# Convolution taps folded into TensorE's weights, the last tokens kept on the partitions, and the attention's maxima ahead of its side products

**Profile.** The page is one execution under the profiler, slowest core; times in us unless marked ns, Lnnn a source line. Parts: engine busy times, 40 slices in busy tenths (PEclk is TensorE's granted clock), DMA queues, the critical chain, the costliest instruction groups (busy, mean ns, idle before and its releaser), DMA issues.

```text
span 565.3 us, 6943 instructions
## 1 busy us (share of the span) xinstructions
PE 436.7 (77%) x2365; PEld 260.8 (46%) x2365; DVE 441.0 (78%) x900; ACT 327.1 (58%) x497; POOL 264.1 (47%) x224
## 2 busy tenths in 40 slices
PE   0869989998899889999797996999895805622770
PEld 0655445554465445654364564566453602222660
DVE  4899878988978898998675876765665785997793
ACT  4675764565557556553854356355554444975564
POOL 7201988778677867561423475722222300006610
PEclk9989999999999999999898997999998956965695
DMA  8905000000010000212737525642422402000013
GB/s 240 363 5 186 1 1 0 2 1 0 0 39 0 1 0 2 37 59 91 149 70 124 93 64 99 120 100 61 98 62 61 97 1 37 1 0 0 1 39 111
DMA packets 84200, 34.19 MB, mean 60 GB/s; under 512 B 72640, under 2 KB 81985, under 8 KB 84164
## 3 DMA queue, kind: packets, MB, share of 16 engines
q1 hardware_dynamic: 84164, 33.74, 24.4%
HBM read 13.81 MB, written 2.10 MB: 28 GB/s over the span
## 4 chain that ended last, share of the span: by engine, by line
DVE 35%; PE 28%; ACT 15%; issue 11%; POOL 8%; DMA 2%; ACTq 0%; DVEq 0%; POOLq 0%
PE ps L1301 28%; DVE reg L815 15%; DVE reg L1077 3%; POOL reg L495 3%; ACT reg L699 2%; DVE stats L821 2%; POOL reg L455 2%; POOL reg L396 2%; DMA reg<-reg 2%; ACT reg L523 1%; ACT xres L795 1%; DVE xres L815 1%; ACT xres L615 1%; DVE reg L1223 1%; DVE reg L1245 1%
## 5 line engine op out<-in xcount | busy, mean ns | idle before, releaser
L1301 PE MATMUL ps<-reg 128*128 128x512 f16 (+2 forms) x880 | 199.3, 386 | 17.2 <-ACT reg L650 6.6
L1301 PEld LDWEIGHTS ps<-reg 128*128 128x128 f16 (+2 forms) x880 | 111.7, 129 | 103.3 <-ACT reg L667 9.2
L483 POOL TENSOR_TENSOR reg<-reg 128x1601 f16<-128x1601 f32 x16 | 51.9, 3241 | 110.7 <-ACT reg L705 110.7
L1301 PE MATMUL ps<-vals,reg 128*128 128x257 f16 (+1 forms) x624 | 79.9, 282 | 6.3 <-ACT reg L699 6.1
L1301 PE MATMUL ps<-keysT,reg 128*128 128x512 f16 (+2 forms) x320 | 69.6, 336 | 12.1 <-DVE xres L815 9.1
L699 ACT ACTIVATE reg<-ps,reg 128x512 f32<-128x512 f32 x64 | 32.8, 596 | 67.2 <-DVE reg L812 67.2
L1301 PEld LDWEIGHTS ps<-vals,reg 128*128 128x128 f16 (+1 forms) x624 | 60.6, 100 | 23.8 <-issue 10.5
L815 DVE SCALAR_TENSOR_TENSOR reg<-ps,ffc,reg 128x511 f32<-128x511 f32 (+2 forms) x56 | 45.2, 823 | 29.9 <-ACT reg L601 23.5
L424 POOL TENSOR_SCALAR reg<-reg 128x512 f32<-128x512 f32 x64 | 40.1, 627 | 55.6 <-ACT reg L650 51.3
L815 DVE SCALAR_TENSOR_TENSOR reg<-ps,reg 128x512 f32<-128x512 f32 x64 | 43.3, 678 | 20.2 <-issue 9.4
L1301 PE MATMUL ps<-reg,w1q 128*128 128x512 f16 (+1 forms) x160 | 35.2, 361 | 25.1 <-DMA reg<-reg 20.8
(11 more groups left out here) (165 smaller groups left out, 676.7 us busy)
## 6 DMA issues: line engine op xcount, KB each, us to landing
xres<-in_x SPq DMA_DIRECT2D x4, 512.0 KB, 5.3
out<-xres SPq DMA_DIRECT2D x4, 512.0 KB, 2.9
reg<-in_xw SPq DMA_DIRECT2D x1, 1280.0 KB, 7.5
xres<-in_ctx SPq DMA_DIRECT2D x1, 1152.0 KB
reg<-in_xT SPq DMA_DIRECT2D x2, 514.0 KB, 7.9
reg<-in_xT SPq DMA_DIRECT2D x2, 513.0 KB, 3.9
reg<-in_WkT SPq DMA_DIRECT2D x1, 1024.0 KB, 7.8
reg<-in_WvT SPq DMA_DIRECT2D x1, 1024.0 KB, 9.9
```

What stands on the lines that cost most here:

```text
L483: eng.tensor_tensor(p16[:, b, 1, 0:TK], p32[:, b], p16[:, b, 0, 0:TK], ALU.subtract).then_inc(S["p_lo"], 1)
L1301: return eng.matmul(out_, lhsT, rhs, start=start, stop=stop, skip_group_check=loose)
```

**Old kernel.**

| what | us |
|---|---|
| median of 3 runs (566.96 to 567.36) | 567.2 |
| the profiled execution's own time | 567.11 |
| its span | 565.3 |
| busy in the span: PE, DVE, ACT, POOL | 436.7, 441.0, 327.1, 264.1 |
| 277 to 427 (attention, 150 us): PE, DVE, ACT, POOL busy | 137.9, 97.0, 80.1, 63.5 |
| last weighed sum read by VectorE (start of the tail) | 447.5 |
| 456 to 566 (tail, 110 us): PE, DVE, ACT, POOL busy | 45.4, 83.4, 69.3, 22.2 |

**Computes.**

```python
x = _layernorm(x + attn(x))
x = _layernorm(x + xattn(x, ctx_768))
x = _layernorm(x + ffn(x))

def ffn(x, w1, conv_w, conv_b, w2):          # D_MODEL 256, D_HIDDEN 1024
    h = bit_linear(x, w1)
    h = depthwise_conv1d(h.transpose(0, 2, 1), conv_w, conv_b)   # 3 taps along the tokens
    h = jax.nn.silu(h.transpose(0, 2, 1))
    return bit_linear(h, w2)

def bit_linear(x, w):   # x rounded to 127 / max|x| steps per token, w to -1, 0, 1 times mean|w|
    return jnp.einsum('bsd,hd->bsh', act_quant(x), weight_quant(w))
```

**Change tried.**

- In the attention VectorE takes the maxima of tile n first and the side products of tile n-1 after them. The last side products are left until after the quantisation of the last chunk.
- The tap weights are loaded as rows, times the weight scale, split into two f16 parts and multiplied into the first layer's ternary weights: three matrices in two parts (`tap_products` on VectorE at tiles 10, 12, 14, `tap_high` on ScalarE at 9, 11, 13).
- Of chunk 2, four of the eight channel tiles are made with these weights, all three taps and both parts summed in PSUM (18 products of 512 columns for a tile); ScalarE reads PSUM through SiLU with the bias. The other four are made as before (`middle`, `conv`).
- Chunk 3 is made with the tokens on the partitions: eight products of a token tile with 512 channels, bias by one more product; SiLU from PSUM, maximum and scale per partition, rounding on ScalarE, a DMA transpose for the second layer.
- SiLU of chunks 0 and 1 begins in the attention's last tiles. Absolute values and running maxima go; one reduction per chunk over the channel tiles (`largest_hidden`) takes their place.
- The reciprocal square root of the last chunk's second normalisation is begun from an integer guess on VectorE, with two more Newton steps, in place of ScalarE's Ln and Exp.
- GpSimd multiplies 8, 8 and 5 channel tiles of chunks 0, 1, 2 (before 6, 6, 3, 3). The last chunk is stored in two halves.

```diff
-POOL_TILES = (6, 6, 3, 3)
+POOL_TILES = (8, 8, 5)
+PE_TAPS = 4
...
-            plan[(TPC * (j - 1) + 1, 5 + 2 * i)] = [("qk", j, i)]
+            plan[(2 if j == 1 else TPC * (j - 1) + 1, 5 + 2 * i)] = [("qk", j, i)]
...
@@ vector, attention loop
-                if n:
-                    sides(n - 1)
...
                         last = largest(n, q)
                     then(last)
                     exponent_bias(n)
+                if 0 < n <= NT:
+                    sides(n - 1)
...
+                if 10 <= n < 16 and n % 2 == 0:
+                    tap_products((n - 10) // 2)
...
+            def tap_products(w):
+                eng.wait_ge(S["tap_hi"], w + 1)
+                then(stt(tap_parts[:, 1], tap_rows[:, w], ffs[:, 6:7], tap_parts[:, 0], ALU.mult, ALU.subtract))
+                for h in range(2):
+                    for kk in range(KC):
+                        last = eng.tensor_tensor(tapw[w][h][:, kk], w1q[:, kk], tap_parts[:, h], ALU.mult)
+                last.then_inc(S["tap_w"], 1)
...
+            def largest_hidden(j):
...
+                eng.tensor_reduce(hmax[:, j * CH:(j + 1) * CH], by_token(j), AX_X, ALU.max, apply_absolute_value=True).then_inc(S["max_out"], 1)
...
+            bank_step((NT, KCH))
             eng.wait_ge(S["xq_hi"], TPC * (NCH - 1) + 1)
             eng.tensor_tensor(by_tiles(xqh[:, 1]), xq32, by_tiles(xqh[:, 0]), ALU.subtract).then_inc(S["xq_lo"], 1)
-            max_a(0)
...
+            bank_step((NT, KCH + 2))
+            for q in range(KCH, 2 * KCH):
+                bank_step((NT + 1, q))
+            conv(4)
+            conv(5)
+            largest_hidden(0)
+            token_scales(0)
+            conv(6)
+            conv(7)
+            border_taps()
+            largest_hidden(1)
+            tile_scale(0)
+            token_scales(1)
+            largest_hidden(2)
+            tile_scale(1)
+            token_scales(2)
+            onto_residual(0)
+            scale_hidden(2)
+            tile_scale(2)
+            onto_residual(1)
+            tile_scale(3)
...
@@ tensor, after the attention
+            def tap_product(c):
+                if c >= 2:
+                    eng.wait_ge(S["c_silu"], c - 1)
+                else:
+                    eng.wait_ge(S["pv_read"], NT - 1 + c)
+                dst, cs, m = ps[:, 6 + c % 2], slice(c * P, (c + 1) * P), 0
+                for w, to, of in ((1, slice(0, CH), slice(0, CH)), (0, slice(1, CH), slice(0, CH - 1)), (2, slice(0, CH - 1), slice(1, CH))):
+                    for kk in range(KC):
+                        for hw, hx in HALVES:
+                            last = mm(dst[:, to], tapw[w][hw][:, kk, cs], xqT[:, 2, hx, kk, of], m == 0, m == 17, loose=True)
+                            m += 1
+                last.then_inc(S["h_ps"], 1)
...
+            def token_product(m):
+                t, half = divmod(m, 2)
+                if m >= 2:
+                    eng.wait_ge(S["t_silu"], m - 1)
+                dst, hs = ps[:, m % 2], slice(half * CH, (half + 1) * CH)
+                mm(dst, row128[0:33], bias_rows[0:33, hs], True, False, loose=True)
...
+                            last = mm(dst[0:n], lhs, tapw[w][hw][:, kk, hs], False, i == 17, loose=True)
...
+            eng.wait_ge(S["tap_w"], 3)
+            eng.wait_ge(S["d_xq"], 16 * 3)
+            for c in range(PE_TAPS):
+                tap_product(c)
+            eng.wait_ge(S["p_out"], KCH * NT)
+            eng.wait_ge(S["hidden_read"], 2 * CT)
+            eng.wait_ge(S["edge_read"], 1)
+            third_product(4)
+            third_product(5)
+            eng.wait_ge(S["d_xq"], 16 * NCH)
+            border_product()
+            eng.wait_ge(S["x_left"], 2)
+            eng.wait_ge(S["tap_bias"], 3)
+            token_product(0)
+            channel_max(0)
+            third_product(6)
+            third_product(7)
+            token_product(1)
+            spread_scales(0)
+            token_product(2)
+            channel_max(1)
+            token_product(3)
+            spread_scales(1)
+            token_product(4)
+            channel_max(2)
+            through_w2(0)
+            token_product(5)
+            spread_scales(2)
+            token_product(6)
+            through_w2(1)
+            token_product(7)
+            through_w2(2)
+            for t in range(TPC):
+                tokens_through_w2(t)
...
@@ scalar, the end of the attention and the tail
+                if n in (9, 11, 13):
+                    tap_high((n - 9) // 2)
...
+                if n >= NT - 1:
+                    silu_rows(0, *((0, 2), (2, 5), (5, CT))[n - NT + 1])
+
+            silu_rows(1, 0, 4)
+            silu_product(0)
+            silu_product(1)
             xq_high()
+            silu_product(2)
+            silu_product(3)
+            left_rows()
...
```

More of the change, by code:

```diff
@@ L298, in hidden, with by_token, borders, token_rows @@
         def hidden(c, j):
-            return h2[:, j // 2, c, (j % 2) * CH:(j % 2 + 1) * CH]
-        def abs_b(c):
-            return habs[:, c] if c < 3 else flat(2 if c % 2 else 6, 2)
+            return h2[:, j, c]
+        def by_token(j):
+            return h2[:, j].rearrange("p c n -> p n c")
+        def borders(j):
+            return h2[:, j, :, 0:CH:CH - 1]
+        def token_rows(i):
+            return [TPC * 3 + t for t in range(2 * i, 2 * i + 2)]
         block = ctx.enter_context(nc.Block())
@@ L382, in _ @@
                     turn_xq(j - 2)
+                if n == 2 * TPC:
+                    eng.wait_ge(S["w_tern"], 4)
+                    eng.wait_ge(S["tail_const"], 2)
+                    for w in range(3):
+                        load(tap_rows[:, w], a["taps"][w].partition_broadcast(P), "d_tp")
+                    for r in (0, 32):
+                        load(bias32[r:r + 1], a["taps"][3].rearrange("(o n) -> o n", o=1), "d_tp")
             turn_xq(NCH - 2)
             turn_xq(NCH - 1)
[L385 to L388, removed]
+            for t in range(TPC):
+                eng.wait_ge(S["t_round"], t + 1)
+                if t == 0:
+                    eng.wait_ge(S["o_ps"], 2)
+                else:
+                    eng.wait_ge(S["d_n"], 16 * t)
+                turn(n3T[:, t], n3[:, t % 2], "d_n")
+            rows = [range(TPC * j, TPC * (j + 1)) for j in range(3)] + [token_rows(i) for i in range(2)]
+            for tiles in rows:
+                eng.wait_ge(S["o_ready"], tiles[-1] + 1)
+                at = slice(tiles[0], tiles[-1] + 1)
+                load(out.rearrange("(t p) c -> p t c", p=P)[:, at], xres[:, at], "d_out")
+            eng.wait_ge(S["d_out"], 16 * len(rows))
         @block.gpsimd
@@ L485, in _ @@
                     ternary(n - TPC - 1)
[L487 to L491, removed]
+            eng.wait_ge(S["p_lo"], NT)
+            eng.memset(minus16, -RND16).then_inc(S["tail_const"], 1)
+            for j in range(3):
                 eng.wait_ge(S["sb_out"], j + 1)
@@ new lines, in round_hidden, with rows_out @@
+            def round_hidden(j):
+                eng.wait_ge(S["m_dve"], sum(CT - n for n in POOL_TILES[:j + 1]))
+                eng.wait_ge(S["m_pool"], sum(POOL_TILES[:j + 1]))
+                if j == 1:
+                    eng.wait_ge(S["d_xq"], 16 * NCH)
+                if j == 2:
+                    eng.wait_ge(S["o_ps"], 1)
+                eng.activation(n16[j % 2], h2[:, j], ACT.Copy, bias=RND16).then_inc(S["n_ready"], 1)
+            def rows_out(j):
+                w = j % 2
+                seeds(w, TPC if j < 3 else 2, f"o_var{w}", f"o_seed{w}", j // 2)
+                eng.wait_ge(S["o_scale"], j + 1)
+                for t, i in enumerate(range(TPC * j, TPC * (j + 1)) if j < 3 else token_rows(j - 3)):
+                    tile = xres[:, i]
+                    eng.activation(tile, tile, ACT.Identity, bias=lnw[:, w, 2, t:t + 1],
+                                   scale=lnw[:, w, 3, t:t + 1]).then_inc(S["o_ready"], 1)
@@ L780, in _ @@
+            middle(4)
+            middle(5)
+            silu_token(0)
+            silu_third(4, 6)
+            scales_out(0)
+            silu_token(1)
+            middle(6)
+            middle(7)
+            silu_third(6, CT)
+            silu_borders()
+            silu_token(2)
             scales_out(1)
+            round_token(0)
+            silu_token(3)
             round_hidden(0)
+            silu_token(4)
+            scales_out(2)
+            round_token(1)
+            silu_token(5)
@@ L782, in _ @@
             round_hidden(1)
-            scales_out(2)
-            scales_out(3)
+            silu_token(6)
+            round_token(2)
+            silu_token(7)
             eng.preload_act_table_set("natural_log_exp_and_others")
             round_hidden(2)
[L787 to L796, removed]
+            round_token(3)
@@ L799, in _ @@
+            for j in range(5):
+                rows_out(j)
         @block.vector
@@ new lines, in border_taps @@
```

(100 more changed lines are left out.)

286 lines of the change are left out of this document (164 added, 122 removed).

**Forecast.** TensorE was to set the tail's pace with 80 us of work; the tail ended the span at 553, 12 us less, and the attention's 5 us made it 548, the time 550 us, range 540 to 561.

**Outcome.** Slower: a run takes 1.3% more time than it did.

The changed kernel takes 575.25 us (median of 4 runs, 573.63 to 576.73), the kernel before 567.28 us (566.96 to 569.05): a ratio of 1.0133, 95% interval 1.0099 to 1.0168. It is slower by 1.3%, where 550 us had been forecast. The profiled execution has a span of 574.9 us (before 565.3).

The account below looks back on a forecast made before the run.

Parts of the forecast that it names:

- 5 us gained: Attention: net gain counted after the maxima-first order and some 15 us of new VectorE work on tap weights.
- the walk through TensorE's tail: Tail from 447.5: TensorE waits about 7 us near 465, runs to about 536; span end then 553, 12 us less.
- With the maxima first, about 3 us leave the loop in six tiles, but TensorE has only about 1 us a tile to give: Attention: side products no longer stand before the maxima; TensorE, busy 138 of 150 us, limits the gain.
- Some 15 us of new VectorE work between tiles 10 and 15: Attention: building the tap weights adds some 15 us on VectorE, counted within the net of 5 us gained.
- The tail's TensorE work is 80 us: Tail: 16.6 us of tap products, 35 us for the last tokens, some 28 us for third chunk, transposes, spreads, second layer.
- It waits about 7 us near 465, then runs to about 536: Tail: TensorE waits for VectorE's remaining side products, about 7 us, then works to about 536.
- Three reductions of some 5 us each, under TensorE's work: Tail: VectorE's maxima shrink to three reductions, priced by 1.23 us for 1,024 elements, hidden under TensorE's work.
- The start of the tail, 447.5: Boundary of attention and tail: the last weighed sum placed at 447.5, the tail running from there to 565.3.
- The end behind it takes some 17 us: After TensorE's run to about 536: last tokens' second layer, residual, normalisation and store take some 17 us.
- The named rival, a granted clock at 0.50 through the tail: Tail: clock stays 0.50 through much of the token products, 35 us cost 65 and more, time about 580; slower 0.10.

Follow-up runs that it names:

- taps alone: The changed kernel with the attention's order put back, side products of tile n-1 ahead of the maxima of tile n, up to tile 16: 584.56 us, ratio 1.0291.

**Why the prediction was wrong.**

The kernel was forecast at 550 us from 567, and it took 575.25. The main cause of the slower time is the making of the tap weights on VectorE in the attention's last tiles: with these multiplications left out and the matrices filled by GpSimd far ahead, all else as changed, the kernel took 561.3 us. That one piece of work costs 14 us. The second cause, nearly as large, is the order of the instructions in the tail: with two ScalarE copies moved up and nothing else, the kernel took 564.5 us, 10.7 us less, and with the rounding of a chunk moved up too 560.75 us.

Against the forecast's own sum the order of the two is the other way. Its span was to end at 548 and ended at 574.9, 26.9 us later: 4.1 us from a misread start of the tail, 7.5 us from the attention (5 us gained in the forecast, 2.5 us lost), 16.4 us from the walk through TensorE's tail (88.5 us in the forecast, 104.9 measured), and 1.1 us back at the end (17 us in the forecast, 15.9 measured).

- **"With the maxima first, about 3 us leave the loop in six tiles, but TensorE has only about 1 us a tile to give": right mechanism, far too small.** With this order alone in the kernel before, the time was 555.4 us, 12 us less. The stretch from the maxima of tile 10 to the last weighed sum fell from 81.0 to 69.1 us. The bound was taken from TensorE's busy time over 150 us of attention (138 of 150, from 277 to 427). The gain lay in the last six tiles alone: of their 81.0 us TensorE was idle for 11.0, 8.0 of them after 427 and so outside that window, and the granted clock fell there besides (0.74 in the stretch 427 to 440). With the order alone TensorE is busy 79.7 of 80 us, at a clock of 1.00.
- **"Some 15 us of new VectorE work between tiles 10 and 15" counted, "5 us gained" as the net: the first failing step.** The work was known and roughly sized (3 taps at 1.28 and 2.50 us, 11.3 us), but the net leaves it almost no cost, as if it filled gaps. It doesn't: behind it in VectorE's program stands the reading of a weighed sum, whose bank TensorE needs for its next scores. From the maxima of tile 10 to the last sum TensorE waited 9.3 us on VectorE, and for the same products (some 530 from 360 us on) it was busy 84.4 instead of 79.7 us, at a mean clock of 0.96 instead of 1.00: 14 us. That stretch takes 83.4 us in the changed kernel, without the making 69.4 us, with the order alone 69.1 us. The load of the tap rows, ScalarE's casts and the early SiLU are in the 69.4 and cost nothing.
- **Not seen: VectorE and GpSimd get in each other's way.** Three groups of VectorE operations with two inputs in SBUF took 5.53, 4.63 and 4.25 us where they take 2.50, 1.67 and 1.28 alone, each time beside GpSimd's subtraction of 3.2 to 3.6 us. The side products, whose first input is in PSUM, stayed at 0.75 us beside it in the kernel before. With GpSimd's subtraction made to wait in three tiles the three groups fell to their lengths alone and the kernel took 571.2 us, 4 us less. The Trainium skill, page "SBUF — State Buffer", section "Who interferes with whom", says that a VectorE instruction with two SBUF inputs contends with a GpSimd instruction that reads SBUF, and calls the shared ports an exclusive lock. The traces agree with it, by the numbers just given. The new order made two such meetings itself, both also present with the order alone, where they cost TensorE no wait: the low part of the quantised rows (1.66 us before, 4.63 us after) and a `tensor_scalar` on 128x1024 elements (0.68 us before, 2.26 us after). In the tail three operations on 8 elements a partition waited out GpSimd's multiplications in the same way (0.98, 1.11 and 1.30 us, else 0.17), 2.9 us on TensorE's longest wait.
- **"The tail's TensorE work is 80 us": right.** From the last sum to the end of chunk 2's second layer, where the walk ends, it is busy 79.7 us.
- **"It waits about 7 us near 465, then runs to about 536": the second failing step, and the largest term of the miss.** It ran to 559.0. In the whole tail it stood 27.1 us, 25.3 of them before 559 and 10.9 of them once. The walk had let every producer start as soon as its input was there. In the program ScalarE's copy of two channel tiles stood behind the scales, the scales behind a token product on TensorE, and TensorE's transposes behind the reduction that needs the copies. Moving the two copies up ended this stand (564.5 us), 2.9 us of it by keeping VectorE's small operations clear of GpSimd. Moving the rounding of chunk 2 ahead of the last token's SiLU and its table load took 3.8 us more (560.75 us), less than the 5.7 us stand that it removed, since TensorE then waited 6.2 us for the residual. With both orders mended the tail is 106.5 us, against 113.7 before: the idea of the tail was worth 7 us in this form, not 12.
- **"Three reductions of some 5 us each, under TensorE's work": mis-sized, and not under it.** They took 7.1 us, and TensorE waited 13.7 us in all for two of them. They were priced from a reduction over neighbouring elements; here the eight elements of a token lie 512 apart. Over neighbours the same number took 4.4 us, and the kernel 569.35 us.
- **The start of the tail, 447.5, was misread.** That row is the sum of tile 14; tile 15's is at 451.6, so the tail before was 113.7 us long, not 118, and 4 us of the forecast came from a boundary in the wrong place.
- **"The end behind it takes some 17 us": right.** From the end of chunk 2's second layer to the end of the span it is 15.9 us.
- **The named rival, a granted clock at 0.50 through the tail, was not the cause.** The mean clock of the tail rose from 0.69 to 0.85. It did fall during the 10.9 us stand (0.50 from 503 to 509) and stayed at 0.50 to 515 with TensorE busy again: 13 products took 5.0 us there, where 25 took as long at 1.00 (460 to 465). That made the stand dearer; the fall followed the wait and didn't begin it.

The two halves nearly add up: before 567.3, order alone 555.4, taps alone 584.6, both 575.25. What is left open: how the 14 us of the weights' making split exactly between VectorE's own work and GpSimd's stretching of it (4 to 5 us are shown for the latter), and why the tail was 1.9 us longer when GpSimd waited. That the mended orders and cheaper weights together would beat 555.4 us was not run.

**What to carry to other kernels.**

Measure the halves of a double change apart: here one gave 12 us and the other took 20, and the sum hid both. Work put on an engine with 35% idle time is free only if what stands behind it in that engine's program can wait; look for the instruction that another engine's next step needs, and for a GpSimd operation beside it. When TensorE is to be made dense, walk the queues of the small engines as queues: two copies filed behind the wrong wait cost 10.7 us with the volumes all as planned. Take a bound from the stretch that the change acts on, not from a longer one beside it.

**What the runs showed of the hardware that was not expected.**

- GpSimd's memset also holds VectorE: beside two memsets of 1.8 us each (the kernel with the matrices filled at tiles 10, 12 and 14) a VectorE `tensor_scalar` on 128x4 elements, else 0.17 us, took 3.58 us. The page "SBUF — State Buffer" of the Trainium skill, section "Who interferes with whom", lists `tensor_scalar` among the operations that can enter the 2-port modes and says that these contend with GpSimd; this row agrees with it, and so does a `tensor_scalar` on 128x1024 elements beside GpSimd's subtraction (2.25 us, else 0.68).
- The size of the VectorE operation doesn't protect it: `tensor_tensor` on 8 elements a partition with both inputs in SBUF took 0.98, 1.11 and 1.30 us while GpSimd multiplied, and 0.17 us with GpSimd idle. The one among them with an input in PSUM took 0.15 us beside the same work.
- The reductions don't contend: one took 7.05 us while GpSimd multiplied beside its first 2.5 us, and 7.13 us with GpSimd idle. The same section of the Trainium skill says that `tensor_reduce` never contends on trn2, which these two rows bear out.
- A reduction of 4,096 f32 elements in groups of eight takes 4.41 us over neighbours and 7.12 us at a step of 512 elements (2 KB), 1.08 and 1.74 ns an element.
